# Two attention layers whose bf16 operands are placed by DMA instead of TensorE transposes

**Profiler page.** The page is one execution under the profiler, slowest core; times in us unless marked ns, Lnnn a source line. Parts: engine busy times, 40 slices in busy tenths (PEclk is TensorE's granted clock), DMA queues, the critical chain, the costliest instruction groups (busy, mean ns, idle before and its releaser), DMA issues. The chain is left out here.

```text
span 3410.4 us, 67241 instructions
## 1 busy us (share of the span) xinstructions
PE 2470.4 (72%) x20480; PEld 1315.5 (39%) x20481; DVE 2074.4 (61%) x5659; ACT 1628.2 (48%) x3484; POOL 1179.4 (35%) x1570
## 2 busy tenths in 40 slices
PE   4999889889978589989888996156646546573750
PEld 2333333333335455555555553134423323352430
DVE  6888888778858477777667774655524334352332
ACT  0777777777752146656555664033423323241330
POOL 4232323232200244444444420532244434424325
PEclk8999999999999889999999997577868767786875
DMA  2000000000000000000000001121122212212221
GB/s 63 1 1 2 2 2 1 2 2 1 1 1 0 0 2 2 2 3 2 3 3 3 2 2 38 34 61 60 57 64 65 64 57 63 63 59 65 85 73 53
DMA packets 128476, 90.37 MB, mean 26 GB/s; under 512 B 19472, under 2 KB 119952, under 8 KB 128144
## 3 DMA queue, kind: packets, MB, share of 16 engines
q0 software_dynamic: 16384, 33.59, 3.2%
q1 hardware_dynamic: 60960, 29.38, 3.1%
q10 hardware_dynamic: 50800, 23.17, 2.3%
HBM read 44.13 MB, written 41.94 MB: 25 GB/s over the span
## 5 line engine op out<-in xcount | busy, mean ns | idle before, releaser
L650 DVE TENSOR_REDUCE l_nmax<-l_ps 128x1 f32<-128x512 f32 (+3 forms) x2048 | 1128.0, 585 | 399.3 <-PE l_ps L448 236.9
L592 ACT ACTIVATE l_PT<-l_ps 128x512 f32<-128x512 f32 (+3 forms) x2048 | 1009.1, 519 | 573.5 <-PE l_ps L467 335.4
L457 PE MATMUL l_ps<-l_Q,l_QK 64*128 64x512 bf16 (+3 forms) x2048 | 664.7, 350 | 70.4 <-ACT l_PT L592 61.9
L438 PE MATMUL l_ps<-l_QK 64*128 64x512 bf16 (+3 forms) x2048 | 604.4, 352 | 119.7 <-DVE l_nmax L650 89.3
L478 PE MATMUL l_ps<-l_PT,vv 128*32 128x512 f32 (+3 forms) x4096 | 474.9, 537 | 1.5 <-ACT l_PT L592 1.1
L438 PEld LDWEIGHTS l_ps<-l_QK 64*128 64x128 bf16 x2048 | 173.3, 94 | 594.4 <-DVE l_nmax L650 463.2
L737 POOL TENSOR_TENSOR parts<-l_nmax,nought 128x16 bf16<-128x16 f32 x128 | 34.1, 266 | 1043.1 <-DVE l_nmax L650 1043.1
L1332 DVE TENSOR_TENSOR moe_h<-moe_ps,moe_sg 128x256 f32<-128x256 f32 x288 | 122.1, 424 | 382.0 <-issue 182.5
L1115 PE MATMUL moe_ps<-moe_w,moe_xinT 128*128 x576 | 339.8, 675 | 0.1
L1188 ACT ACTIVATE moe_xinT<-moe_ps,norm_w 128x128 f32<-128x128 f32 x288 | 105.6, 367 | 393.9 <-PE moe_ps L1110 237.3
L1133 PE MATMUL moe_ps<-moe_w,moe_hT 128*128 x1152 | 204.4, 304 | 122.5 <-issue 62.4
(11 more groups left out here) (250 smaller groups left out, 4222.1 us busy)
## 6 DMA issues: line engine op xcount, KB each, us to landing
moe_xin<-rows_in SPq DMA_DIRECT2D x288, 64.0 KB
rows_out<-moe_y ACTq DMA_DIRECT2D x288, 64.0 KB
x<-in_L_attn_x_dram SPq DMA_DIRECT2D x8, 512.0 KB, 7.2
rows_in<-moe_rows,moe_scat_idx POOLq DMA_INDIRECT x256
moe_yg<-rows_out,moe_gat_idx POOLq DMA_INDIRECT x256
out_dram<-x ACTq DMA_DIRECT2D x8, 512.0 KB, 3.3
moe_w<-in_L_ffn_w_dram SPq DMA_DIRECT2D x2, 1024.0 KB, 6.7
rows_in<-moe_nought SPq DMA_DIRECT2D x32, 64.0 KB
```

Of the source, the lines that this page charges most:

```text
L438: mm = pe.matmul(ps[:, S1[ring(u)], 0:width(i)], QK[rows, r % 4, j // 2, 0, i * P:(i + 1) * P], QK[rows, r % 4, j // 2, 1, 0:width(i)], st ...
L457: mm = pe.matmul(ps[:, S2[u % 2], first(i):SEQ], QK[rows, (r - 2) % 4, j // 2, 1, i * P:(i + 1) * P], Q2[rows, r % 2, j // 2, first(i):SEQ ...
L592: act.activation(PT[:, r % 2, i, j, first(i):SEQ], ps[:, S2[u % 2], first(i):SEQ], ACT.Exp, scale=scale).then_inc(exp_done, 1)
L650: dve.tensor_reduce(nmax[:, r % 2, i, j:j + 1], ps[:, S1[ring(u)], 0:width(i)], X_AXIS, ALU.max, negate=True).then_inc(s1_used, 1)
```

**Timings so far.**

| what | value |
|---|---|
| median of three runs | 3400.8 us (3397.57 to 3402.59) |
| profiled execution, its own time | 3412.12 us |
| span of the profiled execution | 3410.4 us |
| granted TensorE clock, mean over the span | 0.869 of full speed |
| TensorE / VectorE / ScalarE / GpSimd busy | 72% / 61% / 48% / 35% of the span |
| VectorE row maxima, both layers (2048) | 1128.0 us busy, 399.3 us idle before |
| ScalarE exponents, both layers (2048) | 1009.1 us busy, 573.5 us idle before |

**Computes.**

```python
x = x + attention0(layernorm(x))      # softmax(q k^T / sqrt(128)) v
x = x + swiglu_int(layernorm(x))
x = x + attention1(layernorm(x))      # q, k normed per head; causal; @ Wo.T + bo
x = x + experts(layernorm(x))         # top 2 of 8 experts, twice
# attention0
energy = jnp.einsum('bqhd,bkhd->bhqk', q, k)
attn = jax.nn.softmax(energy / jnp.sqrt(jnp.float32(D)), axis=-1)
out = jnp.einsum('bhqk,bkhd->bqhd', attn, v).reshape(B, S, D)
# attention1
q = _layernorm(q, gq, bq)
k = _layernorm(k, gk, bk)
scores = jnp.einsum('nhld,nhmd->nhlm', q, k) * SM_SCALE
scores = jnp.where(causal, scores, NEG)
```

**Modification.** Layer by layer the projections now come out transposed (features on partitions). The weights' columns are reordered so that a partition holds element e of one of four heads. GpSimd splits the transposed queries and keys into three levels, and SyncE places each level by DMA into the 48 slots of `QT` and `KT`: 24 DMAs for each half of the heads, 48 for a batch. The negated maxima of a step go into 48 columns, one 128x128 transpose turns them, ScalarE copies 48 rows to `mrows`, and two DMAs write them into rows 48 to 50 (and 112 to 114) of `QT`; s2 reads `QT` and `KT` as s1 does. The transposes t1 and t2 and the copies into QK and Q2 are gone. PSUM: three banks for s1, three for s2, one for the output, one shared by all the rest with four uses per step. In layer 0 a batch's operands are prepared one batch ahead (before: two). In layer 1 the head norm's gain and offset are applied by ScalarE after a further transpose.

```diff
-        S1, S2, O, M = (0, 1, 2), (3, 4), 6, (5, 7)
+        S1, S2, O, M = (0, 1, 2), (3, 4, 5), 6, (7,)
...
+        levels = sb("levels", [P, 2, 3, SEQ], BF16)
...
+        mparts = mcols[:, 0:48].rearrange("p (k l c) -> p k l c", k=2, l=3)
+        mrows = sb("mrows", [P, 2, P], BF16)
...
+        SLOTS = ((0, 0, 0, 1, 1, 2), (0, 1, 2, 0, 1, 0))
+        FILLS = 16 * 2 * 2 * len(SLOTS[0])
...
+        @block.sync
+        def _(sp):
+            def step(g, r):
+                n, b, qd = 8 * g + r, 2 * g + r // 4, r % 4
+                par = (r // 4) % 2
+                if within(n - 1, STEPS):
+                    own, q0 = ((r - 1) // 4) % 2, 2 * ((r - 1) % 4)
+                    sp.wait_ge(mt_used, n)
+                    for k in range(2):
+                        sp.dma_start(QT[64 * k + 48:64 * k + 51, own, q0:q0 + 2, :], mrows[24 * k:24 * k + 24, (r - 1) % 2, :])\
+                          .then_inc(m_placed, 16)
+                if qd >= 2 and within(b + 1, BATCHES):
+                    half = qd - 2
+                    sp.wait_ge(parts_ready, b + 2)
+                    for a, tile in ((1, KT), (0, QT)):
+                        for k in range(2):
+                            of = slice(64 * k + 32 * half, 64 * k + 32 * half + 32)
+                            for slot, level in enumerate(SLOTS[a]):
+                                to = slice(64 * k + 8 * slot, 64 * k + 8 * slot + 8)
+                                sp.dma_start(tile[to, 1 - par, 4 * half:4 * half + 4, :], levels[of, a, level, :])\
+                                  .then_inc(filled[half], 16)
...
                 def s1(u):
                     j, i = u // 4, u % 4
-                    rows = slice(64 * (j % 2), 64 * (j % 2) + 64)
-                    if u % 8 == 0:
-                        pe.wait_ge(t1_used, 2 * n + 1 + u // 8)
...
+                    rows = slice(64 * (j % 2), 64 * (j % 2) + 48)
+                    pair = 2 * qd + j // 2
+                    if u == 0 and qd % 2 == 0:
+                        pe.wait_ge(filled[qd // 2], FILLS * (b + 1))
+                    if due(freed(S1, n, u)):
+                        pe.wait_ge(s1_used, freed(S1, n, u))
+                    mm = pe.matmul(ps[:, ring(S1, u), 0:width(i)], QT[rows, par, pair, i * P:(i + 1) * P],
+                                   KT[rows, par, pair, 0:width(i)], start=True, stop=not causal)
...
                 def s2(u):
...
                     if u == 0:
-                        pe.wait_ge(t2_used, n - 1)
...
+                        pe.wait_ge(m_placed, 32 * (n - 1))
+                    if due(freed(S2, n - 2, u)):
+                        pe.wait_ge(exp_done, freed(S2, n - 2, u))
...
-                def t1(pair):
...
-                def t2():
...
+                def max_rows():
+
+                    misc_free(1)
                     pe.wait_ge(m_ready, n)
...
+                    pe.transpose(turned_max(r), mcols[:, :], w["identb"][:, :])\
+                      .then_inc(mt_made, 1)
...
-                    if within(n + 1, STEPS) and u in (1, 10):
-                        t1(u // 10)
                     if within(n - 3, STEPS) and u % 4 == 2:
                         av(u // 4)
                     if u == 4:
-                        slot_d()
-                    if within(n - 1, STEPS) and u == 7:
-                        t2()
-                    if u == 13:
-                        slot_e()
+                        if within(n - 1, STEPS):
+                            max_rows()
+                    elif u % 4 == 0:
+                        passing(u // 4)
...
-                    if within(n - 1, STEPS) and u == 8:
-                        act.wait_ge(t2_made, n)
-                        act.activation(Q2[:, (r - 1) % 2, :, :], turns(r, 2), ACT.Copy).then_inc(t2_used, 1)
...
+                    if within(n - 1, STEPS) and u == 6:
+                        act.wait_ge(mt_made, n)
+                        act.activation(mrows[0:48, (r - 1) % 2, :], turned_max(r)[0:48, :], ACT.Copy).then_inc(mt_used, 1)
...
-                    if within(n + 1, STEPS) and u in (2, 11):
-                        pair = u // 11
-                        dve.wait_ge(t1_made, 2 * (n + 1) + pair + 1)
...
-                        dve.tensor_copy(QK[:, (r + 1) % 4, pair, :, :], turns(r, 3 * pair)).then_inc(t1_used, 1)
...
+                if qd == (1 if causal else 2) and within(b + 1, BATCHES):
                     c = Chain(pool, split_chain, SPLIT_LINKS * (b + 1))
...
+                    if due(b + 1):
+                        for half in range(2):
+                            pool.wait_ge(filled[half], FILLS * (b + 1))
...
+                    high, mid, low = (levels[:, :, k, :] for k in range(3))
...
+                    c.link(pool.tensor_copy(high, turnedT[:, :, :]))
+                    c.link(pool.tensor_tensor(rest[:, :, :], turnedT[:, :, :], high, ALU.subtract))
...
+                    c.link(pool.tensor_copy(mid, rest[:, :, :]))
+                    c.link(pool.tensor_tensor(low, rest[:, :, :], mid, ALU.subtract))
+                    if due(b):
+                        pool.wait_ge(s2_made, 16 * QUADS * b)
+                    pool.tensor_tensor(spare[:, :], nought[:, 0, :], nought[:, 0, :], ALU.add).then_inc(parts_ready, 1)
```

More of the change, by code:

```diff
@@ L264, in _ @@
             dve.wait_ge(kept_zero, 1)
+            dve.memset(kept["mcols"][:, :], 0.0)
+            for k in (32, 96):
+                dve.memset(kept["QT"][k:k + 32, :, :, :].rearrange("p a q t -> p (a q t)"), 0.0)
+                dve.memset(kept["KT"][k:k + 32, :, :, :].rearrange("p a q t -> p (a q t)"), 1.0)
             ones = kept["vv"][:, :, :, :, :].rearrange("p a t (s o j) c -> p (a t s) o j c", s=2, o=2)
@@ L271, in _ @@
                 dve.wait_ge(turned, k + 1)
-                if k in heads:
+                if k in packed:
+                    to = dst.rearrange("p (k s e o j) -> p k s e o j", k=2, s=2, e=HD, o=2)
+                    of = ps[:, k % 2, 0:P].rearrange("p (s j k o e) -> p k s e o j", s=2, j=2, k=2, o=2)
+                    for m in range(4):
+                        last = dve.tensor_copy(to[:, m // 2, m % 2, :, :, :], of[:, m // 2, m % 2, :, :, :])
+                    last.then_inc(taken, 1)
+                elif k in heads:
                     to = dst.rearrange("p (s o j e) -> p s o j e", s=2, o=2, j=4)
@@ L369, in run @@
                     step(g, r)
-            for n in range(STEPS - 8, STEPS + 6):
+            for n in range(STEPS - 8, STEPS + (8 if causal else 4)):
                 step(n // 8, n % 8)
@@ L377, in first, with ring, freed @@
             return P * i if causal else 0
[L379 to L387, removed]
+        def ring(bank, u):
+            return bank[u % len(bank) if u < 15 else (1 if len(bank) == 3 else u % 2)]
+        def freed(bank, m, u):
+            if len(bank) == 2:
+                return 16 * m + u - 1
             if u == 0:
@@ L395, in freed, with misc, turned_max @@
             return 16 * m + u - (2 if u < 15 else 1)
+        def misc(r, use):
+            return ps[:, M[use % len(M)], :]
+        def turned_max(r):
+            return misc(r, 1).bitcast(BF16)[:, 0:P]
         def read_of(g, r, use):
             n, b, qd = 8 * g + r, 2 * g + r // 4, r % 4
[L400 to L403, removed]
-            if qd == 0:
[L405 to L408, removed]
+            none = None, 0, False
+            if use == 1:
+                return mt_used, n, within(n - 1, STEPS)
+            if qd == 0 and use in (0, 2):
+                return (n_used, 2 * (b + 1) + 1 + use // 2, within(b + 1, BATCHES)) if causal else none
+            if qd == 0:
+                return xt_used, b + lead + 1, within(b + lead, BATCHES)
+            if qd == 1 and use in (0, 2):
+                return qp_used, 2 * (b + lead) + 1 + use // 2, within(b + lead, BATCHES)
+            if qd == 2 and use in (0, 2):
+                return (g_used, 2 * (b - 2) + 1 + use // 2, within(b - 2, BATCHES)) if causal else none
+            if qd == 3 and use == 0:
+                return v_used, b + 2, within(b + 1, BATCHES)
+            if qd in (1, 3) and use == 3:
                 return fin_chain, 2 * (2 * (b - 1) + qd // 2 + 1), within(b - 1, BATCHES)
-            if qd == 1:
-                return xt_used, b + 3, within(b + 2, BATCHES)
-            return v_used, b + 2, within(b + 1, BATCHES)
+            return none
         def read_before(g, r, use):
-            for k in range(5 * r + use - 2, 5 * r + use - 42, -2):
-                sem_, count, live = read_of(g, k // 5, k % 5)
+            for k in range(4 * r + use - len(M), 4 * r + use - 33, -len(M)):
+                sem_, count, live = read_of(g, k // 4, k % 4)
                 if live:
@@ L422, in attention @@
         block = ctx.enter_context(nc.Block())
+        @block.sync
[19 more added lines that the diff above has]
+                                  .then_inc(filled[half], 16)
+            run(sp, step)
```

(157 more changed lines are left out.)

183 lines of the change are left out of this document (49 added, 134 removed).

**Estimate beforehand.** TensorE's order was taken to bound both attention layers: 128 steps times 1.8 us saved is 230 us, a third bank helping a little, less 15 us for margin and starts. Forecast 3185 us, between 3110 and 3280 us.

**Outcome.** The edit cost 6.4% of the run time.

With the change the kernel takes 3619.95 us (median of 8 runs, 3615.86 to 3624.89) against 3401.31 us before (8 runs): a ratio of 1.0638, 95% interval 1.0622 to 1.0654. It is slower by 6.4%.

A forecast was written before the change was run, and what follows sets the result against it.

The forecast's parts named there:

- TensorE's order sets the pace: Both attention layers: TensorE, busy 269.72 and 269.00 of 300 us, bounds the step of 14.3 us.
- transposes and copies worth 1.8 us a step go: Attention steps: removed TensorE transposes, VectorE and ScalarE copies save 1.8 us each of 128 steps, 230 us.
- the single shared PSUM bank: Attention steps: with coupling to VectorE it takes back some of the saving, from about 12.2 us a step; not sized separately.
- the third bank for exponents: Attention layers: a third bank for the exponents was said to help a little; no size given.
- 24 placements take an estimated 11 us: SyncE's issue of half a batch's placements, estimated at 11 us from weight loads issued 0.47 us apart.
- the first half lands 2 us before it is needed: Layer 0: first 24 placements land about 22 us in, against 24 us when needed.
- A thin margin, worth 15 us: Layer 0's first half of placements lands just in time; 15 us taken off, together with each layer's longer start.
- issue time (26 us of a batch): SyncE's issuing, with two placements of maxima per step included, takes 26 us of a 49 us batch period.
- The other side: Both attention layers: a placement costs over 1 us, TensorE stalls some 9 us every batch, time near 3450 us; slower 0.11.
- The longer start of each layer: Start of both attention layers: longer with the change, its cost inside the 15 us taken off with the thin margin.

**Why the prediction was wrong.**

I forecast 3185 us; the change made the kernel 6.4% slower, 3619.95 us against 3401.31.

**The main cause** is SyncE's queue, which issues in order. The change gives it 48 placements of the operands for each batch, in two rows of 24, and puts the two placements of each step's row maxima into the same queue, in two of the four steps behind such a row. Issuing one takes about 0.7 us, so a row of 24 holds the queue for 17.2 us, longer than a step. In the batch of layer 0 looked at, one pair of maxima was ready at 529.5 us of the span, was issued at 539.4 and landed at 542.2. TensorE stood still twice there, 7.4 and 7.1 us, and after each stall its granted clock was 0.5 of full speed (1.2 of 2.4 GHz) for another 5.8 us. That batch took 63 us; before, four steps of 14.3 us made 57. That the queue is the cause is shown by moving only the maxima's placements to ScalarE: same bytes, same number of DMAs, and the kernel took 3312.83 us, 3.0% less than before the change (ratio 0.9697) instead of 6.4% more. With the 48 placements left out after the second batch it took 3202.7 us on a chip where the kernel before took 3417.39 us.

The Trainium skill, "DMA: Bandwidth & Descriptors", section "Issuing engines are not separate DMA queues", says that issuing from several engines at once saves only the sequencer's time to initiate a DMA, "which is usually small relative to the DMA itself". The first half agrees with the traces: the maxima waited 9.9 us to be issued and landed 1.3 us after their issue ended, so it is the time in SyncE's queue that the move saved. The second half does not hold here: a row of 24 took 17.2 us to initiate and its last DMA landed 1.7 us later, and the time to initiate was what TensorE waited for, while the DMA engines were 10 to 13% busy.

Point by point:

- *TensorE's order sets the pace, and transposes and copies worth 1.8 us a step go.* Right in mechanism and nearly in size. With the operands' placements left out after the second batch, the steady parts of the two layers (first to last exponent) fell from 893.9 to 736.2 us and from 880.2 to 769.6 us, 2.5 us a step in layer 0 and 1.7 us in layer 1, 268 us in all. What the single shared PSUM bank took back and the third bank for exponents gave was not told apart.
- *24 placements take an estimated 11 us, from weight loads issued 0.47 us apart, so that the first half lands 2 us before it is needed.* This step failed first: they took 17.2 us, 0.72 us apart, and the first half came 7.4 us late in layer 0. At 0.47 us apart it would still have come late there, by an estimated 1.4 us: 11.6 us lay between the first issue (503.16) and TensorE's stop (514.76), and the last placement landed 1.7 us after its issue ended (520.44 to 522.17). Why one issue took 0.67 us and not 0.43 is open. The weight loads were of another shape, 64 KB from memory to 128 partitions, where a placement takes 32 partitions of the on-chip memory to 8; but shape is not all, since nine of the same weight loads were issued in 0.66 to 0.76 us in the kernel with the change.
- *A thin margin, worth 15 us.* This step cost the most. The margin was reckoned for the operands alone. That the maxima, needed anew in each step, stand in the same queue was counted as issue time (26 us of a batch) but not as order: a DMA of 6 KB that is ready must wait for up to 24 others. With the maxima issued by ScalarE the kernel took 307 us less; with the operands' placements left out after the second batch instead, and the maxima left with SyncE, it took 110 us less still (3202.7 us). In layer 1, where the operands were less late, the wait for the maxima was the larger one (54.1 us against 16.7 us for the operands from 1500 to 2000 us).
- *The other side: over 1 us per placement, 9 us a batch, 3450 us.* The right place, under a condition that was too strict: 0.7 us was enough, and 14.5 us of standstill in a batch, with half the clock behind it, made it worse than that.
- *The longer start of each layer, within those 15 us.* Mis-sized: in the run that kept all work but moved the maxima, the first exponent still came 31.3 us later than before in layer 0 and the gap between the layers was 9.2 us longer. The first batch's 24 placements of the first half hold SyncE from 74.9 to 92.1 us, and TensorE, idle for 24.0 us, went on at 93.8 us when they had landed.
- *TensorE's clock* was left out of the sum. It stayed near full speed through the short waits of the kernel before (0.98 and 0.99 in the stretches looked at), and was at half in the batch looked at after each of the two standstills. The Trainium skill, "TensorE: Matmul & The Clock Gate", section "HAM oscillation — how this bites in real kernels", describes such a loss of clock after waits for DMA; the trace agrees, with 0.51 and 0.50 after the waits of 7.4 and 7.1 us.

The remedy shown is partial. With the maxima issued by ScalarE, and GpSimd's split of layer 0's operands into levels moved one step earlier, the kernel took 3275.07 us, 4.2% below the kernel before on the same chip; a wait for GpSimd of 3.2 us a batch, made by the earlier split, was left in it. After layer 1's last exponent that kernel takes 1328.7 us, the change as it was 1317.9 us and the kernel before 1310.5 us; why these differ was not looked into.

**What to carry to other kernels.**

When small work moves from a computing engine to DMA, count the issues, not the bytes: an issuing engine works through its list in order, and a transfer that the next step needs must not stand behind a long row of transfers that can wait. Give the urgent one an issuer of its own, or order the list by when each piece is needed. Take the price of an issue from a DMA of the same shape, and from a kernel as close as can be, since here even the same weight load was issued in 0.43 us in one kernel and in 0.68 us in the other. Price a stall like these 7 us on TensorE with the half-speed time behind it.

**What was not expected of the hardware.**

The issue of a placement from on-chip memory to on-chip memory took SyncE 0.67 us (median of 1536, 32 KB each), and 0.708 us for those of 6 KB: a fifth of the bytes saved nothing. ScalarE took 0.721 us for the same 6 KB ones. Weight loads of 64 KB were issued in 0.43 us in the kernel before, but some of the same loads took longer in the kernel after:

```profile
5.02 0.76 SPq L198 DMA_DIRECT2D rawi<-in_L_ffn_w_up_dram  x1
5.82 0.68 SPq L198 DMA_DIRECT2D rawi<-in_L_ffn_w_down_dram  x1
```

These two took 0.43 us each before. In the kernel after, ScalarE issues sixteen loads of 0.1 KB from 2.22 us on, 0.68 us each but for the first, and SyncE's loads are slower from 3.15 us on with one exception. Whether these loads slow SyncE's was not tried; and the placements took 0.67 us in the attention layers, where ScalarE issued no DMA. So neither the shape alone nor a second issuing engine alone is shown to set the price.
